# The output bias of two feed-forward stages, added by GpSimd instead of by one-row products on TensorE

### What does this kernel compute?

```python
# layer 0: the tail of the cross-attention block
x = Q + out @ wo + bo
xn = _layernorm(x, ln2_g, ln2_b)
h = jax.nn.gelu(xn @ w1 + b1, approximate=False)
return x + h @ w2 + b2
...
# layer 3: w and b of each linear layer are themselves computed (a mix, tanh, a product and a sum)
h2 = _layernorm(hs, ln2_g, ln2_b)
m = _student_linear(h2, *cf)
m = _gelu_new(m)
m = _student_linear(m, *cm)      # x @ w.T + b
return hs + m
```

### What was edited?

`b2` is held on all 112 token rows instead of one. In layer 0 it is loaded so; in layer 3 the four inputs of the generated bias are loaded so, and the generated bias comes out on 112 rows. The ninth product goes; the eighth closes the sum. GpSimd adds `b2` to the residual, one instruction per chunk of 112 x 4 x 256, after it has served the norm of the chunk that follows. VectorE waits for that sum (`biased`) before it touches the chunk of `x`. GpSimd's hardware loop over chunks is written out.

```diff
@@ Mlp.build
-        ln, lead = Norm(core, run, "ln"), core.semaphore("lead")
+        ln, lead, biased = Norm(core, run, "ln"), core.semaphore("lead"), core.semaphore("biased")
...
         def _(pool):
-            with pool.Fori(0, NCH) as c:
-                ln.pool(pool, ve_n, po, c)
+            ln.pool(pool, ve_n, po, 0)
+            pool.wait_ge(run.arrived, run.loads)
+            for c in range(NCH):
+                if c + 1 < NCH:
+                    ln.pool(pool, ve_n, po, c + 1)
+                x = core.x[0:T, U * c:U * c + U, :]
+                nc.gpsimd.tensor_tensor(x, x, self.b2.unsqueeze(1).to_broadcast([T, U, D]), ALU.add).then_inc(biased, 1)
             norm_pool(core, lead, 0, U)
...
             def outputs(c):
+                dve.wait_ge(biased, c + 1)
+                core.stand(dve)
                 for u in range(U):
...
                     for i in range(HK):
                         if u == 0:
                             ten.wait_ge(ac_h.sem, ac_h.at(c, "act", i))
-                        nc.tensor.matmul(ps[0:T, 4 + u, 0:D], hT[:, i, u * T:(u + 1) * T], self.w2[:, i, :],
-                                         start=(i == 0), stop=False)
-                    nc.tensor.matmul(ps[0:T, 4 + u, 0:D], core.ones[0:1, 0:T], self.b2, start=False, stop=True).then_inc(pe_o.step("out", u), 1)
+                        ins = nc.tensor.matmul(ps[0:T, 4 + u, 0:D], hT[:, i, u * T:(u + 1) * T], self.w2[:, i, :],
+                                               start=(i == 0), stop=(i == HK - 1))
+                    ins.then_inc(pe_o.step("out", u), 1)
@@ L0Mlp.weights
-        self.b2 = a.load(every(d["L0_xattn_b2"], 1), 1, D)
+        self.b2 = a.load(every(d["L0_xattn_b2"], T), T, D)
@@ L3Mlp.weights
-        row = lambda s: flat(s.rearrange("(a n) -> a n", a=1), 1, 0)
+        row = lambda s: flat(every(s, T), T, 0)
...
-        self.bm = generated(row, d, n + "cm", lambda s: s, False, mix["cm", "b"][0:1, :])
+        self.bm = generated(row, d, n + "cm", lambda s: s, False, mix["cm", "b"][0:T, :])
```

### What does the profiler show before the change?

The page is one execution under the profiler, slowest core; times in us unless marked ns, Lnnn a source line. Parts: engine busy times, 40 slices in busy tenths (PEclk is TensorE's granted clock), DMA queues, the critical chain, the costliest instruction groups (busy, mean ns, idle before and its releaser), DMA issues. The chain is left out here.

```text
span 3536.8 us, 75093 instructions
## 1 busy us (share of the span) xinstructions
PE 3161.7 (89%) x30356; PEld 2187.3 (62%) x30356; DVE 1799.0 (51%) x4527; ACT 1187.0 (34%) x2326; POOL 928.6 (26%) x773
## 2 busy tenths in 40 slices
PE   8997999999977887879778999779997999989989
PEld 3434555555666774657544555479997885566656
DVE  8896544543233363443486666543333763355543
ACT  1222333333223333222225555422222562244433
POOL 1002433432000000324417787611111210104001
PEclk9998999999988998989988999989999999999989
DMA  5223000001033010544601110078886300021100
GB/s 158 65 75 83 9 17 10 9 9 27 25 56 24 4 40 15 142 122 148 193 9 44 31 30 26 22 274 331 325 326 238 113 2 13 29 72 49 53 14 18
DMA packets 173983, 287.23 MB, mean 81 GB/s; under 512 B 79184, under 2 KB 144261, under 8 KB 164338
## 3 DMA queue, kind: packets, MB, share of 16 engines
q1 hardware_dynamic: 166194, 262.48, 24.0%
q0 software_dynamic: 7488, 20.46, 1.7%
HBM read 244.49 MB, written 28.48 MB: 77 GB/s over the span
## 5 line engine op out<-in xcount | busy, mean ns | idle before, releaser
L2667 PE MATMUL ps<-L_ffn_xsT,arena 128*128 128x128 f32 x2584 | 303.8, 276 | 1.1 <-DVE L_ffn_xsT L2466 0.6
L2667 PEld LDWEIGHTS ps<-L_ffn_xsT,arena 128*128 128x128 f32 x2584 | 295.8, 192 | 4.5 <-DVE L_ffn_xsT L2466 3.3
L162 POOL TENSOR_TENSOR rstd<-nsc,mhalf 112x4 f32<-112x4 f32 (+2 forms) x24 | 39.2, 1635 | 900.8 <-DVE nsc L155 899.8
L842 POOL TENSOR_TENSOR L_xattn_rn<-L_xattn_ss,mhalf 125x16 f32<-125x16 f32 (+1 forms) x64 | 185.6, 2901 | 258.6 <-DVE L_xattn_ss L905 258.6
L3348 POOL TENSOR_TENSOR L_xattn_pT<-L_xattn_pT,L_xattn_keep 125x678 int32<-125x678 int32 x128 | 190.2, 1507 | 72.1 <-ACT L_xattn_pT L3603 72.1
L2565 ACT ACTIVATE L_ffn_silu<-ps,arena 128x128 f32<-128x128 f32 x280 | 102.9, 368 | 269.4 <-PE ps L2667 253.7
L2475 DVE SCALAR_TENSOR_TENSOR L_ffn_hT<-ps,arena,L_ffn_silu 128x128 f32<-128x128 f32 x280 | 97.9, 350 | 154.9 <-ACT L_ffn_silu L2565 154.9
L1019 PE MATMUL ps<-arena,L_xattn_cT 128*125 128x512 f32 x384 | 166.1, 592 | 0.0
L723 PE MATMUL ps<-L_attn_prod,arena 128*32 128x448 f32 (+28 forms) x672 | 153.6, 492 | 11.9 <-DVE L_attn_prod L523 11.5
L2344 POOL DMA_INDIRECT L_ffn_rows_out<-L_ffn_ys,L_ffn_dest x78 | 79.6, 1020 | 320.0 <-DVE L_ffn_ys L2484 304.4
L2680 PE MATMUL ps<-arena,L_ffn_hT 128*128 128x256 f32 x646 | 153.0, 381 | 7.6 <-ACT L_ffn_ys L2574 7.4
(11 more groups left out here) (604 smaller groups left out, 6830.2 us busy)
## 6 DMA issues: line engine op xcount, KB each, us to landing
arena<-in_L_ffn_up SPq DMA_DIRECT2D x35, 2056.0 KB, 8.0
arena<-in_L_ffn_down SPq DMA_DIRECT2D x35, 1152.0 KB, 8.5
L_xattn_ctxT<-in_ctxT SPq DMA_DIRECT2D x48, 375.0 KB, 3.5
arena<-in_L_ffn_up SPq DMA_DIRECT2D x43, 384.0 KB, 4.5
L_attn_a<-L_attn_skew SPq DMA_DIRECT2D x16, 784.0 KB, 5.2
L_xattn_ctx<-in_ctx SPq DMA_DIRECT2D x30, 375.0 KB
arena<-L_xattn_kp SPq DMA_DIRECT2D x64, 93.8 KB, 3.3
L_xattn_mask<-in_mask SPq DMA_DIRECT2D x32, 164.1 KB, 8.4
```

The costliest lines, as they stand in the source:

```text
L842: nc.gpsimd.tensor_tensor(rn[0:r, i], ss[0:r, i], core.mhalf[0:r, 0:H], ALU.pow).then_inc(po_r.step("root", i), 1)
L2667: ins = nc.tensor.matmul(ps[:, 2 + b % 4, half * TS:(half + 1) * TS], self.up(i % WU, k, half * HM + m), xsT[:, i % 2, k], start=(k == 0), ...
```

### What were the times without the change?

| | |
|---|---|
| time, median of 3 runs (lowest to highest) | 3537.49 us (3529.81 to 3544.87) |
| span of the profiled execution | 3536.8 us |
| TensorE busy (matmuls) | 3161.7 us, 89% of the span |
| VectorE busy | 1799.0 us, 51% |
| ScalarE busy | 1187.0 us, 34% |
| GpSimd busy | 928.6 us, 26% |
| DMA | 287.23 MB, mean 81 GB/s |

### Did it help?

New time over old: 0.9919, so faster.

The changed kernel took 3509.47 us (median of 4 runs, 3501.75 to 3514.42); the kernel before, run beside it, took 3538.6 us (median of 4, 3529.81 to 3544.87). The ratio is 0.9919 with a 95% interval of 0.9898 to 0.994, so it is 21 to 36 us faster, 29.1 us by the medians. The profiled execution has a span of 3503.8 us against 3536.8 us.

The account below looks back on a forecast made before the run. The prediction took TensorE to bound both blocks: 32 bias products removed at 0.54 to 0.70 us save 17 to 22 us, with GpSimd's sum and wider loads about free. Likeliest 20 us gone, 3517.5 us, range 3507 to 3533.

Parts of the forecast that it names:

- TensorE sets the pace in both blocks: Layer 0 and layer 3 feed-forward blocks: TensorE is the bottleneck; VectorE stood idle 14.50 us before its first output sum.
- the whole bias product lies on TensorE's path: Output groups of both blocks: removing the bias product 32 times saves TensorE 0.54 to 0.70 us each.
- the group without its bias product: TensorE's eight output products alone: at most the 3.71 us span of their sixteen records, estimated 3.55 us, against 4.25 us before.
- the eighth product handing over at 15/16 of the way: End of an output group: the next group can start before the last record's end, giving an estimated 3.55 us per group.
- The break: Idle time ahead of the 32 bias products on TensorE: 0.34 us each, 11.0 us in all, waiting for no one.
- GpSimd's sum costs TensorE nothing: Eight added sums, estimated 2.3 us each, inside VectorE's 14.50 us slack; at most a microsecond or two at block ends.
- the wider bias rows stay hidden: Five 112 KB bias loads, 5.7 us each, hidden behind the stage before; if all exposed, 29 us and 3547 us total.
- the sum of 17 to 22 us: Total saving on TensorE over both blocks: 32 groups times 0.54 to 0.70 us.
- A gain of over half a per cent: Whole kernel faster by more than 17.7 us: chance 0.55; within half a per cent 0.42, slower 0.03.

### Why was the prediction right in kind and low in size?

The main cause: the one-row bias product stood in TensorE's path 32 times and cost 0.80 us each time, 0.43 us for its own two records and some 0.36 us because TensorE's steady run of products broke on the way from 128-row weights to one-row weights and back. Taking it out shortened the two feed-forward blocks from 253.5 to 227.7 us, 25.8 us, of 29.1 us (interval 21 to 36 us) that the kernel gained: 3538.6 to 3509.47 us.

- That TensorE sets the pace in both blocks was right. Before, VectorE waited 14.50 us ahead of its first output sum for the bias product; after, it still waits ahead of all 32 sums, 142.1 us together.
- That the whole bias product lies on TensorE's path was right. With the product put back beside GpSimd's sum the kernel took 3527.17 us against 3527.26 us for the kernel before: all of the gain was gone.
- The term that was mis-sized is the group without its bias product. The prediction bounded it by the span of its sixteen records, 3.71 us, and estimated 3.55 us; it measured 3.45 us. The estimate does not follow from the working given for it: the eighth product handing over at 15/16 of the way makes 3.71 x 15 / 16 = 3.48 us, 0.77 us saved per group and 25 us in all, which would have been close. A span runs to the end of the last record, and the next group starts long before that: 64 records in a row take 13.81 us from the first start to the next product's start, 0.216 us each, though each is shown as 0.38 us long. So 0.80 us went per group, not 0.54 to 0.70, and 25.6 us in all, not 17 to 22. Before, 3.64 us lay between the start of a group and the start of its bias product, and 0.61 us from there to the next group; of these the sixteen records needed 3.45 and the two 0.43, so the break cost about 0.18 us in either stretch.
- The break was seen, as 0.34 us of idle time ahead of the bias product's weight load, 11.0 us in all, but its cause was not, nor the same 0.34 us a second time ahead of the next group's first weight load. These are idle times of the weight loads; the products show none there, so the price of the break has to be read from the starts of the products. It is the change from weights of 128 rows to weights of one row: a bias product with 112 rows broke nothing, a group with it took 3.89 us, and the kernel took 3520.09 us (3527.26 us for the kernel before in the same set). A second one-row product behind the first one added 0.43 us to a group and showed no idle time of its own. Where between 1 and 112 rows the break begins was not tried.
- That GpSimd's sum costs TensorE nothing was right, and so was its estimated length: 2.3 us against 2.35 us. Without the sum and without the last bias the two blocks took 228.0 us, with the sum 227.7 us. It did slow VectorE more than foreseen: four normalizations beside it took 3.09 us in place of 1.38 us. That came out of VectorE's wait for TensorE, 11.49 us in place of 14.50 us.
- That the wider bias rows stay hidden was right: the four of layer 3 landed in 2.5 to 2.9 us and the one of layer 0 in 5.3 us, near the 5.7 us that were priced for each; the layer 3 attention, which loads and prepares four of them, took 199.27 us against 198.86 us, and the stage that loads the fifth 545.05 us against 546.35 us.
- The measured 29.1 us lie some 3 us above the 25.8 us of the blocks. The six profiled executions, which share all code outside the two blocks but for the loads and the preparation of the bias, spent between 3266.3 and 3283.3 us there, and in the second set the kernel without the last bias gained 24.2 us (3527.26 to 3503.08 us). So the 3 us are within what these stages vary by, and no run gives them a cause.
- That the time still came out inside the range owes something to the range: the forecast was 3517.5 us with 3507 to 3533 us around it, wider than the sum of 17 to 22 us, and 3509.47 us lie near its lower end. A gain of over half a per cent was given a chance of 0.55, and 0.81% came.

### What carries over to other kernels?

A bias or another rank-one term that is added by a one-row product at the end of each sum can cost more than its own two records (here 0.80 us against 0.43 us): on an engine that is the bottleneck, look at the start-to-start time of the groups around it, not at its own busy time. Where another engine has a wait longer than the sum, and the term can be added to something that is at hand early, as to the residual here, move it there. If it has to stay on TensorE, spread it over as many rows as the neighbours have: with 112 rows it cost 0.44 us, with one row 0.80 us. And price what is taken away by the pace of starts of the records that stay; their span holds a tail that overlaps with the next ones.

### What did the runs show of the hardware that was not expected?

- In the two blocks TensorE loaded the next weights while products ran as long as row counts stayed at 128 or went from 128 to 112 and back, and stopped on the way from 128 rows to one row and on the way back, about 0.18 us each. Two starts in a row come late by some 0.09 us at each change: with two one-row products, 894.70 - 894.18 and 895.22 - 894.70 are 0.52 us for two records each, against 0.43 us. A change of rows is not the only one that does this. In the layer 0 attention of the kernel before, a product whose weights have 112 rows and 128 columns is followed by one whose weights have 112 rows and 32 columns:

```profile
100.94 0.26 PE L697 MATMUL ps<-ident,L_attn_xn 112*128 112x112 f32 x1
101.13 1.01 PE L702 MATMUL ps<-L_attn_aT,L_attn_v 112*32 112x112 f32 x32
```

They start 101.13 - 100.94 = 0.19 us apart; products like the first, with the same weights' shape, start (891.90 - 891.13) / 8 = 0.10 us apart ahead of the output products of the changed kernel. The Trainium skill, page "TensorEngine Tiling (Array Packing)", section "Key Properties", says that a change of tiling mode, not only of the tile, drains TensorE. The traces agree with it as far as they go: the break came with the change from 128 rows to one, 0.36 us for both ways, and with that from 128 columns to 32, and neither between two one-row products nor between 128 and 112 rows. They do not show which mode an instruction ran in.
- One of VectorE's normalizations (one tensor and two scalars per row in, one tensor out) took up to 2443 ns while GpSimd's sum ran, against a median of 406 ns; the four of the first chunk ran from 879.83 to 882.92 and GpSimd from 879.45 to 881.80. The first of them alone:

```profile
879.83 2.12 DVE L254 TENSOR_SCALAR L_mlp_yn<-y,L_mlp_ln_mv,L_mlp_ln_rs 112x256 f32 x1 [1.50 <-POOL L_mlp_ln_rs L250]
```

It ended at 881.95, just behind GpSimd; the other three took 0.97 us together, their usual pace (1.38 us for four). The Trainium skill, page "SBUF — State Buffer", section "Who interferes with whom", says that a tensor_scalar of VectorE in a two-port mode and an instruction of GpSimd keep each other out of a shared pair of ports for a whole instruction. The 1.71 us by which the four became longer agree with it; that they ran in such a mode the trace does not show.
- The stage behind the layer 0 block, with the same code in all kernels, took 332.85 us at a mean granted clock of 0.86, 326.41 us at 0.88 after the change, and 320.28 us at 0.90 in the kernel with both sum and product. Why the granted clock differed no run shows. That spread of 12.6 us is half as large as the effect that was studied; the block's own stretch has to be read, not the span alone.
